# Last pass of a graph network layer: the h transposes and halves moved one tile ahead, in three engines' lists

## The chip, the cores and the metric

The kernel runs on one core of one Trainium2 chip. The metric is the device time of one execution in microseconds (us); lower is better. The engines are TensorE (PE; PEld is its weight load), VectorE (DVE), ScalarE (ACT), GpSimd (POOL) and SyncE (SP, which issues the transfers). Each works through its own list of instructions in order and waits on semaphores that the others raise.

## The reference

10000 nodes with 512 features, 2500 edges. The input is normalised by rows and goes through two branches, a graph convolution and a slice attention with 8 heads; their sum with x is the new x. Then comes a layer of experts:

```
xn = layer_norm(layernorm(x)) * ln_g + ln_b
probs = softmax(xn @ Wg);  top_p, top_i = top_k(probs, 2);  conf = top_p / sum(top_p)
h = gelu(xn @ W1[e] + b1[e])          # 8 experts, 32 hidden values each
o = h @ W2[e] + b2[e]
combined = sum over the two chosen experts of conf * o
x = x + layer_norm(xn_in + combined) * out_g + out_b
```

The change touches only how the products of this layer are ordered: `h` of a tile, weighted by the experts' shares, is transposed and multiplied by W2.

## The kernel before

Three passes run one after the other over 79 tiles of 128 rows (the last has 16). The first normalises and forms the products for the branches, the second sums the edges and the keys, and a part between them folds weights. The last pass, `third_pass` (from line 1351), does the attention's last product and the experts' layer, and stores the result. The change is in this pass alone.

Every engine's list in the last pass is written by `over_tiles` (line 81): for step s = ..., 0, 1, 2, ... it emits each stage of a list (offset, function) for tile s + offset, in the order of the list. So the lists themselves set the order; there is no planner. The middle steps are a loop unrolled 16 times, the first and last ones are written out.

TensorE's list (line 1505) in one step: `h_transposes` of tile s-5 (two 128x128 transposes into `ps_h`; for the first tile of a group of four also one of the shares, into `ps_c`), `first_layer` of s (13 matmuls of 264 columns into `ps_z`), `x2_transposes` of s+1 (4), `second_layer` of s-5 (7 matmuls of 512 columns into `ps_o`) and `attention` of s+7 (6 of 512 into `ps_a`).

After the first layer ScalarE makes `gelu` (L1620) and VectorE finds the two best experts: `best_two` (L1530) and, behind `low_x2`, `best_places` (L1536). Both free `ps_z`: the next first layer waits for `best_places`. Numbers for the choice and the norms are made by GpSimd for four tiles at once: `shares` (L1679, it begins with `c_gap` at L1686 and waits for the places of the group's last tile), `rstd1` (L1651, begins at L1659) and `rstd2` (L1722, begins at L1728, waits for ScalarE's `square2` at L1606 of the group's last tile). GpSimd also does two things for each tile: `weigh` (L1719: h times its shares; 128x256) and `offset` (L1743). Its list (line 1746) is `weigh` of s-4, `rstd2` of s-6, `offset` of s, `shares` of s, `rstd1` of s+6, where those for groups do something only when their tile closes a group.

`weigh` of a tile feeds `h_transposes`. Their result in PSUM is copied to 16 bits by ScalarE (`high_h`, L1640), VectorE subtracts that copy to get the rest (`low_h`, L1554), and the second layer multiplies both halves. `ps_h` is one buffer; the halves have two. VectorE adds the second layer to x2 with the sum of its row (`add_experts`, L1561), ScalarE squares that (`square2`), and `gain` (L1568) and `finish` (L1578) of tile s-10 make the output.

The lists are in the code below. In all of them a function waits for what it reads and for its buffer; `high_h`, `low_h` and `h_transposes` keep their waits.

Of the kernel before, what the change touches and what calls it, by code (L numbers as in the profile page):

```python
# [80 lines left out]
def over_tiles(eng, unroll, stages):  # L81


    ahead, behind = max(o for o, _ in stages), min(o for o, _ in stages)
    start = unroll * -(-(unroll - behind) // unroll)
    count = (TILES - 1 - ahead - start) // unroll

    def peeled(lo, hi):
        for s in range(lo, hi):
            for o, body in stages:  # L90
                if 0 <= s + o < TILES:
                    body(Tile(s + o))

    peeled(-ahead, start)
    with eng.Fori(0, count) as j:
        for c in range(unroll):
            for o, body in stages:
                body(Tile(start + c + o, unroll, j))
    peeled(start + count * unroll, TILES - behind)
# [1251 lines left out]
def third_pass(nc, keep, f, y_table, out):  # L1351

    with ExitStack() as st:
# [3 lines left out]
        X, Y, R, H, G = 16, Y_SLOTS, 2, 8, GROUP  # L1357
# [50 lines left out]
        def opens(t):  # L1408
            return t.base % G == 0
# [8 lines left out]
        with nc.Block() as block:  # L1418
            @block.sync
            def _(sp):  # L1420
                def load(t):
                    if t.base < Y and t.j is None:
                        return
                    if t.base >= Y:
                        sp.wait_ge(sem["x1_ok"], t.n + 1 - Y)
                    r = t.rows()
                    sp.dma_start(yb[0:r, t.slot(Y), :], y_table[bass.ds(t.n * P, r), :]
                                 ).then_inc(y_in[t.slot(Y)], 16)

                def store(t):  # L1430
                    r = t.rows()
                    sp.wait_ge(sem["o_ok"], t.n + 1)
                    sp.dma_start(out[bass.ds(t.n * P, r), :], ob[0:r, t.slot(R), :]
                                 ).then_inc(out_done[t.slot(R)], 16)

                over_tiles(sp, X, [(9, load), (-10, store)])
                for q in range(R):
                    sp.wait_ge(out_done[q], 16 * len(range(q, TILES, R)))

            @block.tensor  # L1440
            def _(pe):
                def attention(t):
                    b = t.slot(R)
                    if t.base >= R:
                        pe.wait_ge(sem["x1_ok"], t.n + 1 - R)
                    for c in range(2):
                        for n, (qs, ms) in enumerate(((keep.qT_hi, f.m_hi), (keep.qT_lo, f.m_hi),
                                                      (keep.qT_hi, f.m_lo))):
                            last = nc.tensor.matmul(ps_a[:, b, :], qs[:, t.n, c * P:(c + 1) * P], ms[:, c, :],  # L1449
                                                    start=(c == 0 and n == 0), stop=(c == 1 and n == 2))  # L1450
                    last.then_inc(sem["a_ps"], 1)

                def x2_transposes(t):
                    pe.wait_ge(sem["x2_ok"], t.n + 1)
                    if t.base >= 1:
                        pe.wait_ge(sem["xT_lo_ok"], t.n)
                    for k in range(KD):
                        last = nc.tensor.transpose(ps_x[:, k * P:(k + 1) * P],  # L1458
                                                   x2[:, t.slot(X), k * P:(k + 1) * P], keep.ident[:])
                    last.then_inc(sem["xT_ps"], 1)  # L1460

                def first_layer(t):
                    b = t.slot(R)
                    pe.wait_ge(sem["xT_lo_ok"], t.n + 1)
                    if t.base >= 1:
                        pe.wait_ge(sem["best_at_ok"], t.n)
                    nc.tensor.matmul(ps_z[:, 0:ZC], f.ones[:], f.zb16[:], start=True, stop=False)  # L1467
                    for k in range(KD):
                        for n, (xs, ws) in enumerate(((xT_hi, f.w1_hi), (xT_lo, f.w1_hi), (xT_hi, f.w1_lo))):
                            last = nc.tensor.matmul(ps_z[:, 0:ZC], xs[:, b, k * P:(k + 1) * P], ws[:, k, :],  # L1470
                                                    start=False, stop=(k == KD - 1 and n == 2))
                    last.then_inc(sem["z_ps"], 1)

                def h_transposes(t):
                    b = t.slot(R)
                    if opens(t):
                        g = t.uses(G)
                        pe.wait_ge(sem["conf3_ok"], g + 1)
                        if t.base >= G:
                            pe.wait_ge(sem["confT_ok"], g)  # L1480
                        nc.tensor.transpose(ps_c[:, 0:P], conf3[t.slot(R * G) // G].rearrange("p g a e -> p (g a e)"),
                                            f.ident16[:]).then_inc(sem["confT_ps"], 1)
                    pe.wait_ge(sem["h_ok"], t.n + 1)
                    if t.base >= 1:
                        pe.wait_ge(sem["hT_lo_ok"], t.n)
                    for c in range(2):
                        last = nc.tensor.transpose(ps_h[:, c * P:(c + 1) * P], hb[:, t.slot(H), c * P:(c + 1) * P],  # L1487
                                                   keep.ident[:])
                    last.then_inc(sem["hT_ps"], 1)

                def second_layer(t):
                    b = t.slot(R)
                    pe.wait_ge(sem["hT_lo_ok"], t.n + 1)
                    pe.wait_ge(sem["confT_ok"], t.uses(G) + 1)
                    if t.base >= R:
                        pe.wait_ge(sem["t_ok"], t.n + 1 - R)
                    nc.tensor.matmul(ps_o[:, b, :], confT[:, t.slot(R * G) // G, :], f.b2s[:, t.slot(G), :],  # L1497
                                     start=True, stop=False)
                    for c in range(2):
                        for n, (hs, ws) in enumerate(((hT_hi, f.w2_hi), (hT_lo, f.w2_hi), (hT_hi, f.w2_lo))):  # L1500
                            last = nc.tensor.matmul(ps_o[:, b, :], hs[:, b, c * P:(c + 1) * P], ws[:, c, :],  # L1501
                                                    start=False, stop=(c == 1 and n == 2))
                    last.then_inc(sem["o_ps"], 1)

                over_tiles(pe, X, [(-5, h_transposes), (0, first_layer), (1, x2_transposes), (-5, second_layer),
                                   (7, attention)])

            @block.vector
            def _(dve):
# [61 lines left out]
                def finish(t):  # L1571
# [4 lines left out]
                    if t.base >= R:  # L1576
# [1 line left out]
                    nc.vector.scalar_tensor_tensor(ob[:, b, :], x2[:, q, :], rs2[:, q:q + 1], x1[:, q, :],  # L1578
                                                   ALU.mult, ALU.add).then_inc(sem["o_ok"], 1)

                over_tiles(dve, X, [(-10, gain), (-5, low_h), (-10, finish), (6, add_attention), (0, best_two),
                                    (1, low_x2), (0, best_places), (-5, add_experts),
                                    (0, pick)])

            @block.scalar
            def _(act):
# [42 lines left out]
                def high_h(t):  # L1629
# [8 lines left out]
                    if t.base >= R:  # L1638
                        act.wait_ge(sem["o_ps"], t.n + 1 - R)
                    nc.scalar.activation(hT_hi[:, b, :], ps_h[:, 0:HC], ACT.Copy).then_inc(sem["hT_hi_ok"], 1)  # L1640

                over_tiles(act, X, [(-5, high_h), (-6, square2), (0, gelu), (1, high_x2), (6, square1), (0, tanh),
                                    (2, norm1)])

            @block.gpsimd
# [184 lines left out]
```

## Time and profile before

| | before |
|---|---|
| median of 3 runs | 1136.02 us (1135.9 to 1136.36) |
| profiled execution, its time | 1137.46 us |
| its span, first to last instruction | 1135.6 us |
| TensorE busy / VectorE / ScalarE / GpSimd | 91% / 77% / 55% / 49% of the span |
| mean granted TensorE clock | 0.966 |
| last pass | from 711 us to the end |

The profile is of one execution. Its page gives each engine's busy time, the span in 40 slices, the chain of waits that ended last, and the costliest groups of instructions by line. The trace behind it can be asked for a stretch: the timeline lists instructions by their start, with the idle time ahead of one in square brackets and what ended it; the stretch table gives busy time, the granted clock (1.00 is 2.4 GHz, 0.50 is 1.2 GHz) and the transfers' share. Matmuls overlap: one of 512 columns is listed with 0.38 us, while the next starts 0.22 us later. Names like `k_logits` are those of the memory in which many tiles of this pass lie, so the line tells more than the name.

### The profile page before, as it was taken

The page shows a single profiled execution, that of the slowest core. Times are in us where ns is not written, and L with a number is a line of the kernel's source. Part 1 is how long each engine was busy: PE and PEld are TensorE (multiplying, and loading weights), DVE is VectorE, ACT ScalarE, POOL GpSimd, SP SyncE. Part 2 cuts the span into 40 slices and gives each one's busy share as a digit, 9 for nine tenths or more (in the row PEclk, how much of TensorE's full clock was granted, in tenths as well). Part 3 has the DMA queues.
Part 4 walks back from the last instruction along what each step waited for, and adds up shares of the span by engine and source line. Part 5 has one row for each costly group of instructions (what it writes and reads, how often), then busy time and mean ns, then how long its engine had stood idle before and what let it go on. Part 6 is the DMA issues. An engine that isn't in the chain of part 4 may idle for free. (4 is left out here: it accounts for less than half of the span.)

```text
span 1135.6 us, 23910 instructions
## 1 busy us (share of the span) xinstructions
PE 1028.7 (91%) x6213; PEld 582.3 (51%) x6213; DVE 876.1 (77%) x2367; ACT 620.7 (55%) x1289; POOL 552.8 (49%) x983
## 2 busy tenths in 40 slices
PE   4199999999999999995999966899999999999983
PEld 3055555555555555552444433466666666666651
DVE  4579889898898988884445427458989988998987
ACT  2255444455454445543455523577777777777762
POOL 4033332333333333332444431368878887887893
PEclk9599999999999999997999988899999999999998
DMA  3245555555555555543988883213333333333112
GB/s 85 57 172 182 178 181 185 177 186 187 184 176 185 179 178 188 187 148 120 233 235 236 229 160 112 84 57 103 105 103 111 105 110 104 111 111 102 67 63 88
DMA packets 105451, 163.69 MB, mean 144 GB/s; under 512 B 23626, under 2 KB 28793, under 8 KB 105393
## 3 DMA queue, kind: packets, MB, share of 16 engines
q1 hardware_dynamic: 94704, 152.49, 41.8%
q0 software_dynamic: 5120, 10.50, 4.4%
q10 hardware_dynamic: 5568, 0.02, 0.3%
q8 instruction: 24, 0.39, 0.2%
q14 instruction: 35, 0.28, 0.1%
HBM read 75.41 MB, written 87.47 MB: 143 GB/s over the span
## 5 line engine op out<-in xcount | busy, mean ns | idle before, releaser
L747 PE MATMUL ap_h<-w_hi,a_xT 128*128 128x512 f16 x632 | 189.3, 381 | 1.1 <-ACT a_xT L712 1.1
L769 PE MATMUL ap_qk<-w_hi,a_xT 128*128 128x512 f16 x632 | 188.0, 379 | 0.0
L722 ACT ACTIVATE qT_hi<-ap_q 128x256 f32 (+1 forms) x79 | 30.3, 383 | 185.7 <-PE ap_q L781 185.7
L524 POOL TENSOR_TENSOR a_q<-a_q,a_total 128x256 f32<-128x256 f32 x79 | 48.4, 613 | 167.0 <-DVE a_total L625 167.0
L747 PE MATMUL ap_h<-w_lo,a_xT 128*128 128x512 f16 x316 | 120.4, 381 | 0.0
L769 PE MATMUL ap_qk<-w_lo,a_xT 128*128 128x512 f16 x316 | 119.8, 379 | 0.0
L1470 PE MATMUL cp_z<-k_logits 128*128 128x264 f16 x948 | 119.5, 276 | 0.0
L1501 PE MATMUL cp_o<-k_logits 128*128 128x512 f16 x474 | 115.2, 379 | 0.0
L1449 PE MATMUL cp_a<-k_logits,qT_hi 128*128 128x512 f16 x316 | 107.9, 385 | 7.2 <-PEq L1119 7.2
L1743 POOL TENSOR_TENSOR k_logits<-k_logits 128x512 f32<-128x512 f32 x79 | 108.4, 1373 | 1.6 <-ACT c_x L1590 1.5
L999 PE MATMUL bp_g<-b_x,b_k_hi 128*128 128x512 f16 (+1 forms) x316 | 95.9, 385 | 11.3 <-DVE b_k_lo L920 11.3
L747 PEld LDWEIGHTS ap_h<-w_hi,a_xT 128*128 128x128 f16 x632 | 62.0, 98 | 76.5 <-ACT a_xT L712 1.4
L1470 PEld LDWEIGHTS cp_z<-k_logits 128*128 128x128 f16 x948 | 92.7, 98 | 13.6
L681 DVE SCALAR_TENSOR_TENSOR a_x<-a_h,dinv,a_x 128x512 f32<-128x512 f32 x79 | 59.3, 751 | 44.1 <-ACT a_h L731 43.8
L515 POOL TENSOR_SCALAR a_var<-a_mv 128x1 f32<-128x1 f32 x79 | 17.2, 217 | 149.1 <-DVE a_mv L573 130.5
L769 PEld LDWEIGHTS ap_qk<-w_hi,a_xT 128*128 128x128 f16 x632 | 58.5, 98 | 56.0
L712 ACT ACTIVATE a_xT<-ap_x 128x1024 f16<-128x1024 f16 x79 | 80.8, 1022 | 1.9 <-PE ap_x L759 1.9
L1568 DVE SCALAR_TENSOR_TENSOR c_x<-c_x,c_mean,k_logits 128x512 f32<-128x512 f32 x79 | 80.3, 1017 | 1.8 <-POOL c_mean L1730 1.8
L705 ACT ACTIVATE a_x<-a_xn 128x512 f16<-128x512 f32 x79 | 49.7, 630 | 54.2 <-DVE a_xn L560 54.2
L920 DVE TENSOR_TENSOR b_k_lo<-b_k,b_k_hi 128x256 f16<-128x256 f32 (+1 forms) x79 | 33.4, 424 | 57.3 <-ACT b_k_hi L959 57.0
L1516 DVE SCALAR_TENSOR_TENSOR k_logits<-cp_a,m_unscale,c_y 128x512 f32<-128x512 f32 x79 | 59.2, 749 | 15.3 <-PE cp_a L1449 7.3
L1501 PEld LDWEIGHTS cp_o<-k_logits 128*128 128x128 f16 x474 | 46.4, 98 | 47.4
(264 smaller groups left out, 2509.0 us busy)
## 6 DMA issues: line engine op xcount, KB each, us to landing
a_x<-in_x SPq DMA_DIRECT2D x78, 256.0 KB, 2.8
x_table<-a_x SPq DMA_DIRECT2D x78, 256.0 KB, 3.0
h_table<-a_h SPq DMA_DIRECT2D x78, 256.0 KB, 2.1
y_table<-a_x SPq DMA_DIRECT2D x78, 256.0 KB, 2.0
b_x<-x_table SPq DMA_DIRECT2D x78, 256.0 KB, 3.9
c_y<-y_table SPq DMA_DIRECT2D x78, 256.0 KB, 2.7
out_x<-k_logits SPq DMA_DIRECT2D x78, 256.0 KB, 2.0
k_logits<-in_L_mix_W_in SPq DMA_DIRECT2D x2, 1024.0 KB, 7.0
```

The lines of the kernel that those rows point to most:

```text
L681: nc.vector.scalar_tensor_tensor(xb[:, t.slot(X), :], hb[:, t.slot(R), :], keep.dinv[:, bass.ds(t.n, 1)], xb[:, t.slot(X), :], ALU.mult, A ...
L705: nc.scalar.activation(x16[:, b, 0, :], xn[:], ACT.Copy).then_inc(x_hi_ok, 1)
L712: nc.scalar.activation(xT[:, b], ps_x[:, b], ACT.Copy).then_inc(xT_ok, 1)
L747: last = nc.tensor.matmul(ps_h[:, b, :], xT[:, b, half, k * P:(k + 1) * P], ws[:, k, D:2 * D], start=(k == 0 and n == 0), stop=(k == KD - ...
L769: last = nc.tensor.matmul(ps_qk[:, b, :], xT[:, b, half, k * P:(k + 1) * P], ws[:, k, 0:D], start=(k == 0 and n == 0), stop=(k == KD - 1 a ...
L999: last = nc.tensor.matmul(ps_g[:, c, :], ks[:, cols], part, start=(t.j is None and t.base == 0 and n == 0), stop=(t.j is None and t.base = ...
L1449: last = nc.tensor.matmul(ps_a[:, b, :], qs[:, t.n, c * P:(c + 1) * P], ms[:, c, :], start=(c == 0 and n == 0), stop=(c == 1 and n == 2))
L1470: last = nc.tensor.matmul(ps_z[:, 0:ZC], xs[:, b, k * P:(k + 1) * P], ws[:, k, :], start=False, stop=(k == KD - 1 and n == 2))
L1501: last = nc.tensor.matmul(ps_o[:, b, :], hs[:, b, c * P:(c + 1) * P], ws[:, c, :], start=False, stop=(c == 1 and n == 2))
L1516: nc.vector.scalar_tensor_tensor(x1[:, q, :], ps_a[:, b, :], f.m_unscale[:], yb[:, t.slot(Y), :], ALU.mult, ALU.add, accum_out=sum1[:, q:q ...
L1568: nc.vector.scalar_tensor_tensor(x2[:, q, :], x2[:, q, :], mean2[:, q:q + 1], f.gain[:], ALU.subtract, ALU.mult).then_inc(sem["gained_ok"], 1)
L1743: nc.gpsimd.tensor_tensor(x1[:, q, :], x1[:, q, :], f.offset[:], ALU.add).then_inc(sem["offset_ok"], 1)
```

## The change

The transposes of h and its two halves are made for tile s-4 in place of s-5, and stand at other places of the lists. On TensorE `h_transposes` goes from the head of a step to behind `x2_transposes`, ahead of `second_layer`. On VectorE `low_h` goes from between `gain` and `finish` to between `low_x2` and `best_places`, ahead of `add_experts`. On ScalarE `high_h` goes from the head to behind `high_x2`, ahead of `square1`. GpSimd's and SyncE's lists are as they were, and no function's body changes.

```diff
-                over_tiles(pe, X, [(-5, h_transposes), (0, first_layer), (1, x2_transposes), (-5, second_layer),
+                over_tiles(pe, X, [(0, first_layer), (1, x2_transposes), (-4, h_transposes), (-5, second_layer),
                                    (7, attention)])
...
-                over_tiles(dve, X, [(-10, gain), (-5, low_h), (-10, finish), (6, add_attention), (0, best_two),
-                                    (1, low_x2), (0, best_places), (-5, add_experts),
-                                    (0, pick)])
+                over_tiles(dve, X, [(-10, gain), (-10, finish), (6, add_attention), (0, best_two), (1, low_x2),
+                                    (-4, low_h), (0, best_places), (-5, add_experts), (0, pick)])
...
-                over_tiles(act, X, [(-5, high_h), (-6, square2), (0, gelu), (1, high_x2), (6, square1), (0, tanh),
+                over_tiles(act, X, [(-6, square2), (0, gelu), (1, high_x2), (-4, high_h), (6, square1), (0, tanh),
                                     (2, norm1)])
```

## Rows read from the trace of the kernel before

**Rows 1.** Stretch table: stretch, length, busy us of PE, PEld, DVE, ACT, POOL, clock, transfers.
```profile
758.79:1075.33 316.54, 316.49 (x2066) 207.29 (x2065) 283.49 (x717) 237.78 (x544) 258.02 (x448) 1.00 0.32 102
```

**Rows 2.** Chain of waits, 840 to 866 us: start, length, engine and line.
```profile
848.94 0.22 PE cp_h L1487 x2
849.16 0.11 PE cp_z L1467
...
851.06 0.22 PE cp_o L1497
...
852.57 1.29 PE cp_a L1449 x6
```

**Rows 3.** Timeline of GpSimd, 857 to 878 us: start, duration, line, operation.
```profile
857.75 0.20 POOL L1686 TENSOR_TENSOR c_gap<-k_logits 128x4 f32<-128x4 f32 x1 [0.67 <-DVE k_logits L1536]
...
861.29 0.61 POOL L1719 TENSOR_TENSOR k_logits<-k_logits 128x256 f32<-128x256 f32 x1
...
863.10 0.61 POOL L1719 TENSOR_TENSOR k_logits<-k_logits 128x256 f32<-128x256 f32 x1
865.27 0.34 POOL L1728 TENSOR_SCALAR c_var<-c_ssq 128x4 f32<-128x4 f32 x1 [1.56 <-ACT k_logits L1606]
...
872.28 0.62 POOL L1719 TENSOR_TENSOR k_logits<-k_logits 128x256 f32<-128x256 f32 x1
...
874.08 1.06 POOL L1719 TENSOR_TENSOR k_logits<-k_logits 128x256 f32<-128x256 f32 x1
...
877.49 0.20 POOL L1686 TENSOR_TENSOR c_gap<-k_logits 128x4 f32<-128x4 f32 x1 [0.67 <-DVE k_logits L1536]
```

**Rows 4.** Timeline of TensorE, h transposes of tiles 0 and 2 of that group.
```profile
863.60 0.39 PE L1487 MATMUL cp_h<-ident,k_logits 128*128 128x128 f32 x2
...
873.46 0.38 PE L1487 MATMUL cp_h<-ident,k_logits 128*128 128x128 f32 x2
```

**Rows 5.** Timeline, GpSimd and TensorE, the one period in which weigh came late.
```profile
912.51 0.61 POOL L1719 TENSOR_TENSOR k_logits<-k_logits 128x256 f32<-128x256 f32 x1
...
913.18 0.44 PE L1487 MATMUL cp_h<-ident,k_logits 128*128 128x128 f32 x2
913.46 0.28 PE L1467 MATMUL cp_z<-k_logits,ones 128*128 128x264 f16 x1
```

**Rows 6.** Timeline of the drain, four engines: from a second layer to rstd2.
```profile
1107.02 0.75 DVE L1561 SCALAR_TENSOR_TENSOR c_x<-cp_o,c_o_scale,c_x 128x512 f32<-128x512 f32 x1 [0.66 <-PE cp_o L1501]
...
1123.59 0.39 PE L1497 MATMUL cp_o<-k_logits 128*128 128x512 f16 x1 [1.64 <-DVE k_logits L1554]
...
1125.32 0.75 DVE L1561 SCALAR_TENSOR_TENSOR c_x<-cp_o,c_o_scale,c_x 128x512 f32<-128x512 f32 x1 [1.12 <-PE cp_o L1501]
...
1126.11 0.72 ACT L1606 ACTIVATE k_logits<-c_x,c_sum 128x512 f16<-128x512 f32 x1 [2.72 <-DVE c_x L1561]
...
1127.09 0.53 POOL L1728 TENSOR_SCALAR c_var<-c_ssq 128x4 f32<-128x4 f32 x1 [7.97 <-ACT k_logits L1606]
```

**Rows 7.** Timeline of the ramp: first layer of tile 3, and the first shares.
```profile
737.87 0.27 PE L1467 MATMUL cp_z<-k_logits,ones 128*128 128x264 f16 x1 [0.36 <-DVE k_logits L1536]
...
741.51 0.24 POOL L1686 TENSOR_TENSOR c_gap<-k_logits 128x4 f32<-128x4 f32 x1 [1.49 <-DVE k_logits L1536]
```

**Rows 8.** Timeline of VectorE, 853 to 859 us: gain, low_h, finish, the next gain.
```profile
853.28 1.64 DVE L1568 SCALAR_TENSOR_TENSOR c_x<-c_x,c_mean,k_logits 128x512 f32<-128x512 f32 x1
...
854.85 0.41 DVE L1554 TENSOR_TENSOR k_logits<-cp_h,k_logits 128x256 f16<-128x256 f32 x1
...
855.18 0.77 DVE L1578 SCALAR_TENSOR_TENSOR k_logits<-c_x,c_rs,k_logits 128x512 f32<-128x512 f32 x1
...
858.38 0.74 DVE L1568 SCALAR_TENSOR_TENSOR c_x<-c_x,c_mean,k_logits 128x512 f32<-128x512 f32 x1
```

**Rows 9.** Timeline of GpSimd, starts of shares for the second and the eighteenth group.
```profile
758.79 0.20 POOL L1686 TENSOR_TENSOR c_gap<-k_logits 128x4 f32<-128x4 f32 x1 [2.75 <-DVE k_logits L1536]
...
1075.33 0.20 POOL L1686 TENSOR_TENSOR c_gap<-k_logits 128x4 f32<-128x4 f32 x1 [0.67 <-DVE k_logits L1536]
```

**Rows 10.** Stretch table, three microseconds of the drain.
```profile
1106.00:1109.00 3.00, 1.23 (x8) 0.57 (x7) 2.23 (x9) 1.38 (x4) 2.43 (x5) 1.00 0.23 87
```

## The prediction

> **What bounds the kernel now.** I read the page's share of the span and its slices first (the last pass runs from about 711 us to the end, TensorE at 9 tenths or more for most of it), then the stretch table of the last pass, the chain of waits in one stretch of it, and GpSimd's timeline over one period of four tiles. Between the second and the last-but-one full group TensorE is busy 316.49 of 316.54 us at a granted clock of 1.00 [rows 1]. The chain of waits there holds TensorE alone, and the reader is to see that its pieces join without a gap: h transposes 0.22 (848.94), first layer and x2 transposes 851.06 - 849.16 = 1.90, second layer 852.57 - 851.06 = 1.51, attention 1.29, in sum 4.92 us a tile [rows 2]. Four tiles take 316.54 / 16 = 19.78 us [rows 1], and two starts of `shares` on GpSimd, once in four tiles, lie 877.49 - 857.75 = 19.74 apart [rows 3]. So in the steady part no wait is left that an earlier transpose could remove; only the ramp and the drain have any.
>
> GpSimd is the other side. Call tiles 0 to 3 by their place in the group, and a step s by its first layer's tile. GpSimd's list is: step 0 `weigh`, `offset`; step 1 `weigh`, `rstd2`, `offset`, `rstd1`; step 2 `weigh`, `offset`; step 3 `weigh`, `offset`, `shares`. In a period of 19.74 us it waits 0.67 before `shares` and 1.56 before `rstd2` [rows 3]. `weigh` of tile 2 stands behind `rstd1` and ends at 872.28 + 0.62 = 872.90; TensorE starts that tile's h transposes at 873.46 [rows 4]. The slack is 0.56 us. In one period it is gone: `weigh` starts at 912.51, ends at 913.13, and the transposes start at 913.18 [rows 5].
>
> **The change, part by part.** The numbers of instructions stay: per tile two transposes, one ScalarE copy, one VectorE subtraction, 79 times. Only places move, no DMA is issued elsewhere, and no queue of SyncE is passed.
>
> TensorE: the transposes of tile t move from the head of step t+5 to step t+4 behind the x2 transposes, ahead of second layer and attention, that is 1.51 + 1.29 = 2.80 us earlier against the rest [rows 2]. GpSimd's order is as before, so they now stand in the same step as the `weigh` that feeds them. Slack 0.56 - 2.80 is negative for tile 2. Tile 0: `weigh` ends at 861.29 + 0.61 = 861.90, the transposes started at 863.60 [rows 3, 4]; 1.70 - 2.80 is negative too. Tiles 1 and 3: `weigh` ends at 863.71 and 875.14 [rows 3], and their transposes stand one step of 4.92 behind those of tiles 0 and 2, at 868.52 and 878.38; slacks of 4.81 and 3.24 are enough. Behind the two waiting transposes are queued the second layer (VectorE's sum waits for it), the attention of s+7 and the next first layer.
>
> This closes a loop: `shares` → `weigh` 0 → transposes 0 → second layer of tile 3 → VectorE's sum → ScalarE's square → `rstd2` → `rstd1` → `weigh` 2 → transposes 2 → second layer, attention → first layer of tile 3 → best two → `shares`. Its length per four tiles:
> start of `shares` to start of `weigh` 0, 861.29 - 857.75 = 3.54; `weigh` 0.61 [rows 3]. Its end to the matmul behind the transposes: 913.46 - 913.13 = 0.33 [rows 5]. Second layer to the sum 1125.32 - 1123.59 = 1.73, sum to square 0.79, square to `rstd2` 0.98 [rows 6]; these three come from the drain, where each of them was the last to end. `rstd2` to `weigh` 2: 872.28 - 865.27 = 7.01; `weigh` 0.62 [rows 3]. Again 0.33, then 1.51 + 1.29 = 2.80 for second layer and attention [rows 2]. First layer of tile 3 to `shares`: in the ramp, with no subtraction for h and an idle VectorE, 741.51 - 737.87 = 3.64 [rows 7]; the change puts that subtraction between the one for x2 and the search for the places, 855.18 - 854.85 = 0.33 at the rate of the queue, 0.42 at most [rows 8]. I take 3.64 + 0.33 = 3.97.
> Sum: 3.54 + 0.61 + 0.33 + 1.73 + 0.79 + 0.98 + 7.01 + 0.62 + 0.33 + 2.80 + 3.97 = 22.71 us against 19.78: 2.93 more per group. TensorE's own work in it stays 4 × 4.92 = 19.7, so it stands still about 3 us of each period, ahead of transposes 0 and transposes 2.
>
> What lies beside it: between `weigh` 0 and `rstd2` GpSimd has 865.27 - 1.56 - 861.90 = 1.81 us of `offset` and `weigh` 1 [rows 3]; the loop's 0.33 + 1.73 + 0.79 + 0.98 = 3.83 is longer, so its wait grows from 1.56 to 2.02. Between `weigh` 2 and `shares` it has 877.49 - 0.67 - 872.90 = 3.92 of its own [rows 3], the loop 0.33 + 2.80 + 3.97 = 7.10; that wait grows from 0.67 to 3.2. ScalarE holds the copy of h behind the two waiting transposes, with square and norm for later tiles behind it; the x2 that norm makes is transposed in the next step, over 3 us later, and the square that `rstd1` needs stands in step 1, where nothing waits for `weigh`. I count them at nothing; were that square the last, the loop would grow by a few tenths. VectorE gets `finish`, which reads what `gain` wrote, straight behind `gain`; before, the subtraction lay between them. It is busy 283.49 of 316.54 us [rows 1], 17.7 a group, and so has 5 us of room in 22.71 for that wait. If the room failed, `finish` would still not be in the loop; the sums behind it in the list would be late.
>
> Bounds of one group's surcharge: below, only the wait at tile 2 closes the loop and `rstd2` finds its square ready: 22.71 - 2.02 = 20.69, +0.91. Above, the contended durations: three of the loop's GpSimd instructions at the price at which `weigh` stands in its slow form, 1.06 against 0.61, +0.45 each: 24.06, +4.28. I stay at +2.93, whose terms come from rows of the same instructions; the slow forms are in part in it already (the 0.74 us `gain` lies beside the 3.54 of `shares`).
>
> How often: `shares` starts at 758.79 (second group) and 1075.33 (eighteenth), 16 periods [rows 9]: 16 × 2.93 = 46.9. The first group (741.51 [rows 7] to 758.79, 17.28 us, without `rstd2`) pays between nothing and 22.71 - 17.28 = 5.4; I take 3. Behind 1075.33 the attention runs out; the two last groups, in which the loop is shorter by that, pay perhaps 2 together (at most twice 2.93, 6), while the drain wins: the last six sums, 1107.02 to 1125.32, 18.30 us, each wait for the transposes, the copy and the subtraction of their own step (the last second layer sat idle 1.64 us until the subtraction, its sum 1.12) [rows 6]. With these a step ahead, VectorE's durations for a step, 0.74 + 0.77 + 0.41 [rows 8] + 0.75 [rows 6] = 2.67, would set the five steps, 13.4, a gain of up to 4.9; but the first of them needs `weigh` of tile 75, which stands behind the last `shares` in GpSimd's list, so I take 2. The end is put at 0, between -5 and +6.
> Sum 46.9 + 3 + 0 = +50. The span is 1135.6 in a profiled execution of 1137.46, which is 1.4 above the median of 1136.02; I add the difference to the median: about 1186 us.
>
> **Port.** VectorE's `gain`, which reads two tensors in SBUF, takes 0.74 us at 858.38 and 1.64 at 853.28 where it meets GpSimd's `offset`, and `weigh` takes 1.06 instead of 0.61 at 874.08 [rows 3, 8]. The Trainium skill ("SBUF — State Buffer", section "Who interferes with whom") says that a VectorE instruction with two SBUF inputs contends with a GpSimd one that reads SBUF and that the one issued second is blocked for the other's whole duration. Both rows agree with it. By this rule `gain` and `finish` back to back could hold GpSimd longer than the pair parted by the subtraction, which is rival (b).
>
> **The rivals.**
> (a) Only half the loop closes, +0.91 a group: 16 × 0.91 + 3 = +18, 1154 us. For it: `rstd2` already has a wait of 1.56 that could absorb part. Against: the second layer of tile 3 stands behind transposes 0 in TensorE's list, so the square cannot come early.
> (b) GpSimd slowed by VectorE on the loop, +4.28 a group: 16 × 4.28 + 3 = +72, 1208 us. For it: `weigh` in 1.06 instead of 0.61 and `gain` in 1.64 instead of 0.74 [rows 3, 8]. Against: the longer the period, the more both engines idle, and the slow forms met in the old phase may go.
> (c) Faster: GpSimd runs further ahead than the trace shows, the loop stays under 19.76, and the drain's 4.9 is the whole effect: 1131 us. It decides where `weigh` 2 ends 2.80 - 0.56 = 2.24 us earlier than now; GpSimd's waits in a period, 0.67 + 1.56 [rows 3], are just that much, but both are waits for TensorE's own results, which do not come earlier.
> (d) Nothing: the moved order leaves each wait where it was, within 2.3 us of 1136. Only if ramp and drain cancelled and the loop did not bind.
> (e) The stalls lower TensorE's clock. From 1106 to 1109, in the drain, the engine works 1.23 of 3 us at a granted 1.00 [rows 10], far emptier than 19.7 of 22.7. A lowered clock would add more than (b); I give it no chance of its own apart from (b)'s.
>
> **How the numbers follow.** Forecast 0.76, (a) 0.09, (b) with (e) 0.08, (c) 0.04, (d) 0.03. A measurement of this kernel can tell 0.2%, 2.3 us, from no change. Slower: 0.93; same: 0.03; faster: 0.04. The forecast's own range is ±0.6 us a group (10 us) and the ends of ramp and drain, 1173 to 1199. The range reaches up to (b), and down half way to (a): 1164 to 1208.
>
> **What would show it.** Right: the starts of `shares` about 22.7 us apart; TensorE waiting for `weigh` ahead of the h transposes twice in four tiles, together 3 us; GpSimd waiting about 2 us for the square before `rstd2` and over 3 us for the best places before `shares`; the second layer never waiting for VectorE's subtraction; sums in the drain closer than 3.5 us. Wrong: a distance of 19.8, or a wait of TensorE at another line than the h transposes.

## The result and the profile after

The changed kernel takes 1198.45 us (median of 5 runs, 1198.04 to 1199.48) against 1136.02 for the kernel before: 1.0551 times as long (95% interval 1.0536 to 1.0567), 62.4 us more. The forecast was 1186, range 1164 to 1208. The profiled execution took 1199.48 us, with a span of 1197.7.

From here on line numbers are those of the changed kernel, in which everything behind VectorE's list stands one line higher: `weigh` is L1718, `shares` begins at L1685, `rstd1` at L1658, `rstd2` at L1727, its square is L1605, the copy of h L1639. TensorE's and VectorE's functions have kept theirs.

The stretch table of the last pass, from the second to the eighteenth start of `shares`, and of three pieces behind that (stretch, length, busy us of PE, PEld, DVE, ACT, POOL, granted clock, transfers); the last three rows are read further down:

```profile
762.51:1131.97 369.46, 325.60 (x2066) 205.88 (x2064) 277.02 (x717) 236.53 (x544) 245.66 (x449) 1.00 0.27 88
1158.00:1160.00 2.00, 2.00 (x8) 0.96 (x7) 0.51 (x2) 0.13 (x1) 0.32 (x1) 0.50 0.00 0
1168.00:1172.00 4.00, 0.00 (x0) 0.00 (x0) 2.10 (x5) 1.11 (x3) 3.09 (x9) 0.88 0.34 131
1172.00:1176.00 4.00, 3.68 (x11) 1.69 (x12) 0.42 (x1) 0.38 (x1) 1.41 (x3) 0.50 0.00 0
```

The first row answers [rows 1]: the same 16 periods, which took 316.54 us, take 369.46, so 23.09 each. TensorE, busy all but 0.05 us before, now stands idle 43.86 us of it, 2.74 a period; the other 9.1 of the 52.9 us are in its busy time (325.60 against 316.49 us for the same 2066 matmuls). VectorE, ScalarE and GpSimd are all busy a little less than before. No engine is the bound any more. Where the time went, in us of the span: the 16 periods +52.9; the first group, 762.51 - 742.31 = 20.20 against 17.28, +2.9; the start of the pass +0.8; from the eighteenth `shares` to the end 65.73 against 60.27, +5.5. Sum +62.1.

GpSimd's timeline over one period, in answer to [rows 3] (start, duration, line, tile; in brackets the idle time ahead and what ended it):

```profile
807.60 0.20 POOL L1685 TENSOR_TENSOR c_gap<-k_logits 128x4 f32<-128x4 f32 x1 [4.09 <-DVE k_logits L1536]
...
811.32 0.62 POOL L1718 TENSOR_TENSOR k_logits<-k_logits 128x256 f32<-128x256 f32 x1
...
815.74 0.52 POOL L1727 TENSOR_SCALAR c_var<-c_ssq 128x4 f32<-128x4 f32 x1 [2.01 <-ACT k_logits L1605]
...
819.93 1.95 POOL L1665 TENSOR_TENSOR c_rs<-c_base,powers 128x8 f32<-128x8 f32 x1
...
822.90 0.61 POOL L1718 TENSOR_TENSOR k_logits<-k_logits 128x256 f32<-128x256 f32 x1
...
830.63 0.20 POOL L1685 TENSOR_TENSOR c_gap<-k_logits 128x4 f32<-128x4 f32 x1 [4.09 <-DVE k_logits L1536]
```

And TensorE's instructions in the same period that had to wait, in answer to [rows 4]:

```profile
811.41 0.23 PE L1481 MATMUL cp_c<-ident,k_logits 128*128 128x128 f16 x1 [0.81 <-POOL k_logits L1711]
811.99 0.44 PE L1487 MATMUL cp_h<-ident,k_logits 128*128 128x128 f32 x2 [0.34 <-ACT k_logits L1634]
823.57 0.44 PE L1487 MATMUL cp_h<-ident,k_logits 128*128 128x128 f32 x2 [1.52 <-POOL k_logits L1718]
```

The two views are to be read together. TensorE stops at two places, at tile 0 (first for the transpose of the shares, L1481, which is part of the same function, then for h) and at tile 2, 1.15 + 1.52 us. GpSimd stops at two places, 2.01 and 4.09 us. And each stop of one ends with something the other made just then: 811.32 + 0.62 = 811.94 is the end of `weigh` 0, TensorE goes on at 811.99; 823.51 is the end of `weigh` 2, it goes on at 823.57. (The row at 811.99 names ScalarE's copy of the shares, L1634, which ends beside `weigh` 0; in the code the h transposes wait for `weigh` and only for the copy of the group before.) That mutual pattern, with none of the engines full, is what a closed loop looks like.

### The profile page after: what moved, and what is told of

It is laid out like the page before. It is cut to its first block and busy times, and to the rows that moved or that the text cites. A ratio compares the mean times of both kernels' runs of the same rounds, so it can differ in the third digit from the quotient of the medians.

```text
span 1197.7 us, 23910 instructions
## 1 busy us (share of the span) xinstructions
PE 1042.2 (87%) x6213; PEld 582.9 (49%) x6213; DVE 869.8 (73%) x2367; ACT 619.8 (52%) x1289; POOL 537.8 (45%) x983
## 5 line engine op out<-in xcount | busy, mean ns | idle before, releaser
L1501 PE MATMUL cp_o<-k_logits 128*128 128x512 f16 x474 | 118.0, 386 | 0.0
L1742 POOL TENSOR_TENSOR k_logits<-k_logits 128x512 f32<-128x512 f32 x79 | 101.1, 1281 | 1.6 <-ACT c_x L1589 1.5
L1605 ACT ACTIVATE k_logits<-c_x,c_sum 128x512 f16<-128x512 f32 x79 | 56.7, 718 | 38.3 <-DVE c_x L1561 38.2
L1561 DVE SCALAR_TENSOR_TENSOR c_x<-cp_o,c_o_scale,c_x 128x512 f32<-128x512 f32 x79 | 59.3, 750 | 23.1 <-PE cp_o L1501 23.1
L1619 ACT ACTIVATE k_logits<-cp_z,z_unscale 128x256 f32<-128x256 f32 x79 | 37.4, 473 | 74.4 <-PE cp_z L1470 74.4
```

Source lines behind the costliest of these rows:

```text
L1561: nc.vector.scalar_tensor_tensor(x2[:, q, :], ps_o[:, b, :], o_scale[:, q:q + 1], x2[:, q, :], ALU.mult, ALU.add, accum_out=sum2[:, q:q + ...
L1605: nc.scalar.activation(square[:, 1], x2[:, q, :], ACT.Square, bias=sum2[:, q:q + 1], scale=-float(D), accum_out=ssq2[:, q:q + 1]).then_inc ...
L1742: nc.gpsimd.tensor_tensor(x1[:, q, :], x1[:, q, :], f.offset[:], ALU.add).then_inc(sem["offset_ok"], 1)
```

## The experiments

Times are medians; ratios are to runs of the kernel before on the same chip, with a 95% interval. "Period" is the distance of two starts of `shares`.

**1. The new place on TensorE undone, the two others kept.**

```diff
-  over_tiles(pe, X, [(0, first_layer), (1, x2_transposes), (-4, h_transposes), (-5, second_layer),
+  over_tiles(pe, X, [(-5, h_transposes), (0, first_layer), (1, x2_transposes), (-5, second_layer),
```

> TensorE's list as before the change, VectorE's and ScalarE's as after it. Theory L (the loss is the loop that the place of the h transposes on TensorE closes with GpSimd's weigh): the waits of TensorE for weigh go. Instead the search for the best places, which now stands behind the subtraction of h, comes 1.5 us after the transposes at the head of the step, and the next first layer waits for it: about 1.35 us a tile, a group near 25 us, 1236 us in all, with TensorE idle at the first layer, not at the transposes. Theory V (the loss of 62 us is made by VectorE's and ScalarE's new order, wherever TensorE has the transposes): unchanged near 1198 us.

Measured 1241.04 us, one execution, against 1135.98. The table of waits between 800 and 1100 us (who waited for whom, total us, times, longest):

```profile
ACT k_logits L1639 <- PE cp_h L1487: 90.5, 36, 3.0
...
PE cp_z L1467 <- DVE k_logits L1536: 55.1, 47, 1.2
...
PE cp_h L1487 <- POOL k_logits L1718: 1.6, 5, 0.3
```

TensorE's waits for `weigh` are down to 1.6 us in 300. In their place it pays the second row, at the first layer of every tile, because the places of the best experts now wait behind `low_h`, and the next first layer waits for the places. The three edits belong together: here the copy and the subtraction moved ahead with their producer left behind are worse than all three moved.

**2. VectorE's subtraction alone put back to the end of its list.**

```diff
-  (-4, low_h), (0, best_places), (-5, add_experts), (0, pick)]
+  (0, best_places), (-5, add_experts), (0, pick), (-4, low_h)]
```

> The change, with VectorE's subtraction of h moved to the end of its list, behind the experts' sum and the pick. Theory L: the loop is shorter only by the subtraction ahead of the best places, 0.33 us a group: near 1193 us, a group 22.8 us, TensorE still waits for weigh twice in four tiles. Theory V: without the subtraction ahead of the places and the sum the time goes back to 1136 to 1145 us.

1197.79 us, ratio 1.0547 (1.0522 to 1.0572), no different from the change. As long as TensorE's list is the change's, VectorE's is not the cause. The wait ahead of `shares` fell from 4.09 to 3.76 us, just the 0.33 of the subtraction that had stood ahead of the search, and most periods are 22.87 instead of 23.03; but half of the gain was eaten by GpSimd's power in `rstd1` (2.12 us, as it now starts 0.59 us before the end of a `gain`; 1.95 in the change, 0.41 before the end of one). Some periods are longer, the longest with 24.90 us, in which the clock reads 0.50 from 913 to 916 us.

**3. On TensorE the transposes behind the second layer.**

```diff
-  (-4, h_transposes), (-5, second_layer),
+  (-5, second_layer), (-4, h_transposes),
```

> The change, with TensorE's h transposes of tile s-4 put behind the second layer of s-5 in place of ahead of it (1.51 us later in the step); VectorE's and ScalarE's lists as in the change. Theory L: the second layer of tile 3 no longer waits for weigh of tile 0, and weigh of tile 2 has only the attention to wait for; best places come 1 us later. The loop is 3.59 + 0.62 + 1.81 + 7.45 + 0.62 + 0.40 + 1.29 + 4.95 = 20.7 us at most, 20.2 at the faster durations of GpSimd: 1142 to 1155 us, 1148 taken. Theory V: 1190 us or more.

1189.23 us, ratio 1.0466 (1.0443 to 1.0489). My theory, that this alone opens the loop, missed by 41 us. VectorE's timeline shows the second link, `low_h` and behind it the sum that `rstd2` needs:

```profile
902.18 0.42 DVE L1554 TENSOR_TENSOR k_logits<-cp_h,k_logits 128x256 f16<-128x256 f32 x1 [1.58 <-ACT k_logits L1639]
902.52 0.08 DVE L1536 MATCH_VALUE_LOAD k_logits<-k_logits,cp_z 128x8 f32 x1
902.59 0.17 DVE L1536 FIND_INDEX8 k_logits<-k_logits,cp_z 128x8 uint32<-128x8 f32 x1
902.67 0.73 DVE L1561 SCALAR_TENSOR_TENSOR c_x<-cp_o,c_o_scale,c_x 128x512 f32<-128x512 f32 x1
```

The second layer no longer waits for `weigh` 0 (which ends at 901.23), but its sum stands behind a subtraction that does. `rstd2` starts 3.19 us after `weigh` 0 instead of 3.80, no earlier.

**4. GpSimd's weigh one step earlier, behind `shares`; nothing else.**

```diff
-  over_tiles(pool, X, [(-4, weigh), (-6, rstd2), (0, offset), (0, shares), (6, rstd1)])
+  over_tiles(pool, X, [(-6, rstd2), (0, offset), (0, shares), (-3, weigh), (6, rstd1)])
```

> The change, with GpSimd's weigh made one step earlier (tile s-3) and put behind offset and shares and ahead of rstd1, so that weigh of tile 2 no longer stands behind rstd1. Theory L: the wait at tile 2 goes, the one at tile 0 stays, since shares must come first: a loop of 3.59 + 0.62 + 0.40 + 2.81 + 2 x 4.92 + 3.98 = 21.2 us a group, 1163 us. If tile 0's wait costs nothing: 1136 to 1140. Theory V: unchanged near 1198 us.

1168.88 us, ratio 1.0295 (1.0269 to 1.0322), period 21.55. Some 6 us over what was expected, but in the way that was expected: `weigh` 2 is free of `rstd1`, and of TensorE's waits only that of tile 0 is left:

```profile
PE cp_c L1481 <- POOL k_logits L1711: 14.9, 14, 1.3
```

So half of the loss hung on `weigh` 2, and a second loop, `shares` to `weigh` 0 and back, holds the rest.

**5. Experiments 2 and 3 together.** The diff is that of both.

> TensorE's transposes behind the second layer as in the run that had 1189 us, and VectorE's subtraction of h at the end of its list. Theory L2 (the loop has a second link that theory L left out: in VectorE's list the experts' sum stands behind the subtraction, so the sum of tile 3, and with it rstd2, waits for weigh of tile 0 even where the second layer does not): without that link the loop is 3.85 + 0.61 + 2.2 + 7.0 to 7.45 + 0.62 + 0.35 + 1.29 + 3.65 = 19.6 to 20.0 us a group against TensorE's 19.78: 1133 to 1142 us, 1138 taken. Theory L without that link: only the 0.33 us of the best places go, about 1184 us.

1174.22 us, ratio 1.0319 (1.0291 to 1.0347), period 21.97. Missed by 36 us. With two links open, ScalarE's timeline shows a third:

```profile
853.09 0.38 ACT L1639 ACTIVATE k_logits<-cp_h 128x256 f16<-128x256 f32 x1 [0.49 <-PE cp_h L1487]
853.37 0.71 ACT L1597 ACTIVATE k_logits<-k_logits,c_sum 128x512 f16<-128x512 f32 x1
...
854.08 0.80 ACT L1589 ACTIVATE c_x<-k_logits,c_shift,c_rs 128x512 f32<-128x512 f32 x1
854.78 0.71 ACT L1605 ACTIVATE k_logits<-c_x,c_sum 128x512 f16<-128x512 f32 x1
```

The copy of h waits for the transposes of tile 0, and `square1`, `norm1` and the `square2` of the group's last tile (the first operation of the next step) stand behind it, so `rstd2` at 855.75 still comes 3.19 after `weigh` 0 ended. A step later `square1`, again behind the copy of h, is late for `rstd1`, which waits 0.57 us.

**6. The kernel before with weigh one step earlier**, as in experiment 4.

> The kernel before, with GpSimd's weigh of tile s-3 behind shares in place of tile s-4 at the head. The steady part is bound by TensorE alone and stays at 19.78 us a group. In the drain the waits of TensorE for weigh, 2.26, 0.47, 0.34 and 0.72 us, go: 1132 to 1134 us. If what waits there is GpSimd's whole work and not its order: 1136.

1137.55 us against 1137.79, ratio 0.9999 (0.9982 to 1.0015). It gains nothing: in the kernel before TensorE stood idle only 0.05 us in the steady part, and the period stayed at 19.76. The few us I expected in the drain did not come either.

**7. Experiments 3, 2 and 4 together.**

> Transposes one tile ahead but behind the second layer, the subtraction of h at the end of VectorE's list, and GpSimd's weigh of tile s-3 behind shares. Theory L2: no link of the loop is left: weigh of tile 2 does not stand behind rstd1, weigh of tile 0 ends 7.9 us after the first layer of tile 3 starts, its transposes are reached after 8.3. Steady part 19.78 us a group as before the change, drain shorter by 3 to 6 us: 1130 to 1134 us. If VectorE's or ScalarE's place of the h halves costs anything by itself, more than 1136.

1147.62 us, ratio 1.0094 (1.0072 to 1.0117), period 20.40. Far better than the change, but not the 1130 to 1134 expected: in nearly every period the transposes of tile 0 still wait (at 844.14, 0.34 us, behind the transpose of the shares). In that period `shares` to `weigh` 0 takes 3.99 us instead of 3.54; 0.24 of it is the wait for ScalarE's hyperbolic tangent (0.73 instead of 0.49), which stands behind a `square1` that stood behind the copy of h.

**8. The offset on 64 columns.** Most of the addition of `out_b` is left out.

```diff
-  nc.gpsimd.tensor_tensor(x1[:, q, :], x1[:, q, :], f.offset[:], ALU.add
+  nc.gpsimd.tensor_tensor(x1[:, q, 0:64], x1[:, q, 0:64], f.offset[:, 0:64], ALU.add
```

> The change, with GpSimd's offset done on 64 of 512 columns, so that most of out_b is left out of the result. Theory L2: one offset (1.27 us, 0.3 then) stands in the loop between rstd2 and rstd1, the others beside it: 0.97 us a group less, 16 groups and the ends: near 1182 us. If GpSimd's total work set the time, three more offsets a group would count: near 1140 us. If TensorE's or VectorE's order alone set it: 1198 us.

1195.19 us, ratio 1.0505 (1.0477 to 1.0534). That is nearer to the rival in which TensorE's or VectorE's order alone sets the time (1198) than to the 1182 expected: 0.95 us was taken out between `rstd2` and `rstd1`, and nearly nothing came back.

```profile
891.13 0.32 POOL L1742 TENSOR_TENSOR k_logits<-k_logits 128x64 f32<-128x64 f32 x1
892.32 0.19 POOL L1658 TENSOR_SCALAR c_base<-c_ssq 128x4 f32<-128x4 f32 x1 [0.86 <-ACT k_logits L1597]
```

The room turned into a wait of `rstd1` for ScalarE's `square1`: `rstd2` to `rstd1` takes 892.32 - 889.16 = 3.16 us here and 819.07 - 815.74 = 3.33 in the change. So a branch beside GpSimd's, through TensorE's attention and first layer and ScalarE's list, is only some 0.2 us shorter. The loop has two strands there, and shortening one is no test; experiment 12 lengthens GpSimd's strand instead.

**9. All three orders as the data need them.** Experiment 5, and the copy of h last on ScalarE.

```diff
-  over_tiles(act, X, [(-6, square2), (0, gelu), (1, high_x2), (-4, high_h), (6, square1), (0, tanh),
-                      (2, norm1)])
+  over_tiles(act, X, [(-6, square2), (0, gelu), (1, high_x2), (6, square1), (0, tanh),
+                      (2, norm1), (-4, high_h)])
```

> The change with three edits: transposes of h behind the second layer, low_h at the end of VectorE's list, high_h at the end of ScalarE's. Theory L3 (the loop is kept closed by three lists in turn: TensorE's second layer behind the transposes of tile 0, VectorE's sum behind low_h, ScalarE's squares behind high_h): rstd2 comes 0.75 us earlier after weigh of tile 0 than with two edits and rstd1 about 1.0 us earlier, so a period of about 21.0 instead of 21.97 us, 16 x -1.0: 1158 us (1150 to 1164). Rival: ScalarE's place of high_h costs nothing, 1174 us as with two edits.

1155.20 us, ratio 1.0171 (1.0143 to 1.0198), period 21.04 in most cases. As expected: the third link was worth 0.93 us a group.

**10. The same with weigh one step earlier.**

> The same three edits and GpSimd's weigh a step earlier, behind shares. L3: with the third list free too, weigh of tile 2 no longer stands behind rstd1 and nothing of the loop is as long as TensorE's own 19.7 us: 1138 us (1133 to 1142), no difference from the kernel before or nearly. Rival: 1148 us as with weigh earlier and ScalarE's list as the change has it.

1144.61 us, ratio 1.0079 (1.0063 to 1.0095), period 20.3. That is 6 us over what I expected, and as a ratio no different from experiment 7 (1.0094, and the intervals overlap). The chain of waits over the end of a period (start, length, piece):

```profile
852.16 1.68 POOL c_rs L1665
...
853.90 0.21 POOL c_shift L1667
...
854.14 0.02 ACT c_x L1589
...
854.86 0.37 ACT k_logits L1639
...
855.25 0.04 DVE k_logits L1554
...
855.60 1.09 DVE c_x L1568
...
856.71 1.00 DVE k_logits L1578
...
857.84 0.09 DVE k_logits L1516
...
859.50 0.21 POOL c_gap L1685
```

The last edit made a new link. The copy of h now stands behind `norm1` (L1589), which waits for `rstd1`'s result; VectorE's subtraction waits for the copy, and `gain`, `finish`, the attention's sum and the best experts stand behind the subtraction. So `rstd1` holds up `shares` through two lists in which the copy and the subtraction are only passing by.

**11. The copy and the subtraction last, TensorE as the change has it.**

> The change with low_h at the end of VectorE's list and high_h at the end of ScalarE's; TensorE's list stays the change's (transposes of h ahead of the second layer). If TensorE's place alone holds the loop closed, the two other orders give no more than low_h alone did: 1196 us (1190 to 1200), period 22.7 to 23.0. Rival: the places in VectorE's and ScalarE's lists carry the loop each by itself, 1165 to 1180.

1197.43 us, ratio 1.0542 (1.0514 to 1.0570), period 22.9 to 23.1 mostly. As long as TensorE keeps the transposes ahead of the second layer, the two other orders are worth nothing.

**12. A second power in `rstd2`.**

```diff
...
+  nc.gpsimd.tensor_tensor(spare[:], var2[:], f.powers[:, 0, :], ALU.pow
+                          ).then_inc(sem["spare_ok"], 1)
+  pool.wait_ge(sem["spare_ok"], g + 1)
```

> The change, with the power of rstd2 computed a second time into a spare tile, between rstd2 and the next offset on GpSimd (1.04 us in the trace of the change, about 1.1 with the wait for its end). Theory L: it stands on the loop, so each of some 17 groups grows by it one to one: 1198 + 17 x 1.1 = 1217 us (1213 to 1222), and GpSimd's wait ahead of shares stays at 4.1 us. Rival: GpSimd is idle over half the time and waits 4.1 us ahead of shares and 2.0 ahead of rstd2 in a group, which swallows it: 1198 (1196 to 1201).

1243.42 us, ratio 1.0933 (1.0903 to 1.0963). GpSimd, idle over half of the span, swallowed nothing, which tells against the rival; but 45 us is far more than the 19 expected. Two things make it up. In the six of 16 periods in which the clock holds at 1.00, the period is 24.4 to 24.9 us. In one of 24.65, against 23.03 in the change, the 1.62 are the 1.01 of the power, 0.07 for its end, and some 0.85 for `rstd1`'s first operations, which start while VectorE's `gain` and `finish` run (0.52 and 0.71 us instead of 0.19 each), less 0.28 for its power, which no longer does (1.67 instead of 1.95). The other ten periods have 25.0 to 27.5 us. The stretch table through one of them:

```profile
853.00:856.00 3.00, 0.39 (x3) 0.36 (x4) 0.69 (x1) 0.09 (x1) 2.75 (x7) 1.00 0.47 136
856.00:859.00 3.00, 3.00 (x11) 1.14 (x9) 1.34 (x6) 1.79 (x4) 2.57 (x3) 0.63 0.00 0
859.00:862.00 3.00, 3.00 (x20) 1.88 (x18) 2.17 (x4) 0.81 (x2) 0.00 (x0) 0.80 0.24 85
```

TensorE stands nearly still from 853 to 856, waiting for `weigh` 2, and is then granted 0.63 and 0.80 of its clock while it works through what had waited. Its timeline in the period before, where the clock held, and in this one (in this run lines stand one higher):

```profile
830.95 0.44 PE L1488 MATMUL cp_h<-ident,k_logits 128*128 128x128 f32 x2 [3.15 <-POOL k_logits L1719]
...
831.44 1.46 PE L1502 MATMUL cp_o<-k_logits 128*128 128x512 f16 x6
...
855.61 0.44 PE L1488 MATMUL cp_h<-ident,k_logits 128*128 128x128 f32 x2 [3.15 <-POOL k_logits L1719]
...
856.10 2.10 PE L1502 MATMUL cp_o<-k_logits 128*128 128x512 f16 x6
```

After the same stop of 3.15 us the second layer takes 1.46 us in the one and 2.10 in the other, so in such periods the stall is paid a second time, at the clock. An estimate from the six others, whose mean is 24.60: 16 x (24.60 - 23.09) = 24 us belong to the loop, the remaining 20 or so to the clock.

## What of the prediction held, step by step, and what did not

**The bound and the closing of the loop: right.** Both slacks turned into waits of TensorE, at tiles 0 and 2 and nowhere else, and none at tiles 1 and 3. TensorE stands idle 2.74 us a period, "about 3" was predicted. GpSimd waits 2.01 us ahead of `rstd2` (2.02 predicted), which tells against rival (a), and 4.09 ahead of `shares`. There 3.2 was worked out: the loop's side of it is 7.12 as foreseen, but GpSimd's own work beside it fell from 3.92 to 3.03, since `weigh` 3 and the `offset` behind it no longer stand in their slow forms. The second layer never waits for the subtraction. Experiment 12 shows that work put on the loop is not swallowed by GpSimd's idle time, and 4 that freeing `weigh` 2 alone takes away about half of the loss.

**The terms.** Of the period shown above: `shares` to `weigh` 0 3.72 (3.54 taken), `weigh` 0.62, its end to `rstd2` 3.80 (3.83), `rstd2` to `weigh` 2 7.16 (7.01), `weigh` 0.61, its end to `shares` 7.12 (7.10), in sum 23.03 against 22.71. Over all 16 periods, by the same rows of each, the four terms are 3.59, 3.83, 7.33 and 7.11. Those that go through TensorE, VectorE and ScalarE, though taken from ramp and drain, came out within 0.03 us. Mis-sized was `rstd2` to `weigh` 2, all on GpSimd: 7.33 (7.14 to 7.92) where I had taken 7.01 from a period of the kernel before, in which its mean is 7.07. The groups of GpSimd's instructions by line over the 16 periods (busy us, mean ns of one, idle before), of the kernel before:

```profile
L1666 POOL TENSOR_TENSOR c_rs<-c_base,powers 128x8 f32<-128x8 f32 x16 | 27.1, 1692 | 1.3
...
L1659 POOL TENSOR_SCALAR c_base<-c_ssq 128x4 f32<-128x4 f32 x16 | 8.5, 530 | 1.3
...
L1728 POOL TENSOR_SCALAR c_var<-c_ssq 128x4 f32<-128x4 f32 x16 | 5.3, 330 | 22.6 <-ACT k_logits L1606 22.6
...
L1663 POOL TENSOR_SCALAR c_down<-c_sum 128x4 f32<-128x4 f32 x16 | 3.6, 228 | 1.3
```

and of the kernel after:

```profile
L1665 POOL TENSOR_TENSOR c_rs<-c_base,powers 128x8 f32<-128x8 f32 x16 | 29.8, 1862 | 1.3
...
L1727 POOL TENSOR_SCALAR c_var<-c_ssq 128x4 f32<-128x4 f32 x16 | 8.1, 505 | 32.5 <-ACT k_logits L1605 32.5
L1662 POOL TENSOR_SCALAR c_down<-c_sum 128x4 f32<-128x4 f32 x16 | 7.4, 460 | 1.3
...
L1658 POOL TENSOR_SCALAR c_base<-c_ssq 128x4 f32<-128x4 f32 x16 | 3.1, 194 | 1.5 <-ACT k_logits L1597 0.2
```

Four operations of the term changed: +0.17, +0.18, +0.23 and -0.34 us, in sum +0.24, which is nearly the 0.26 between the means of the term. These are the same instructions on the same few columns; what differs is where they start against VectorE's `gain` and `finish`. One that starts while such an instruction runs is stretched by a good part of what is left of it: in the period above the power starts at 819.93, 0.41 us before the end of a `gain` from 819.57, and takes 1.95 us, and at 911.79 `c_down` (L1662) starts 0.70 us before the end of a `gain` and takes 0.78 instead of 0.23. One that starts first is not stretched: at 849.84 in the kernel before the power takes its 1.67 us with a `finish` from 849.95 wholly beside it. Where both start within 0.04 us, as `c_down` at 819.61, the rows do not tell which was first, and it takes 0.23. Rival (b), GpSimd slowed by VectorE, was thus at work at a fraction of its price. The Trainium skill ("SBUF — State Buffer", section "Who interferes with whom") says that a VectorE instruction with two SBUF inputs contends with a GpSimd one that reads SBUF, that the port pair they share is an exclusive lock, and that the order of issue decides who is blocked. The trace agrees, as the 1.95 and 1.67 us of the power show (`gain` and `finish` read two tiles each). Off the loop the meetings became rarer: the mean of `gain` fell from 1054 to 782 ns, that of `weigh` from 756 to 616.

**The periods' sum** is therefore 52.9 instead of 46.9. The first group cost 2.9 where I took 3, which is luck: it was a choice between 0 and 5.4. No miss cancels another: 6.0 us in the periods, 5.5 at the end and 0.8 at the start all lie on the slow side.

**The end: wrong.** I put it at 0, between -5 and +6; it is +5.5. The two last full groups, 20.26 and 15.74 us against 19.06 and 12.63, cost 4.3 where I took 2. And the drain, which I let gain 2, lost 1.2. I had seen that its first transposes need the `weigh` of tile 75 behind the last `shares`, but not what stops here do to the clock, nor that there is another. TensorE's timeline:

```profile
1156.00 0.23 PE L1481 MATMUL cp_c<-ident,k_logits 128*128 128x128 f16 x1 [1.65 <-POOL k_logits L1711]
...
1157.07 2.43 PE L1501 MATMUL cp_o<-k_logits 128*128 128x512 f16 x6
...
1159.51 2.16 PE L1470 MATMUL cp_z<-k_logits 128*128 128x264 f16 x12
...
1165.98 1.46 PE L1501 MATMUL cp_o<-k_logits 128*128 128x512 f16 x6
1172.32 0.69 PE L1487 MATMUL cp_h<-ident,k_logits 128*128 128x128 f32 x2 [4.88 <-POOL k_logits L1718]
...
1173.22 2.77 PE L1501 MATMUL cp_o<-k_logits 128*128 128x512 f16 x6
...
1176.74 2.02 PE L1501 MATMUL cp_o<-k_logits 128*128 128x512 f16 x6
...
1183.22 0.43 PE L1487 MATMUL cp_h<-ident,k_logits 128*128 128x128 f32 x2 [2.57 <-POOL k_logits L1718]
```

In the last full group it stands still for 1.65 us, and then a second layer takes 2.43 us instead of 1.46 and a first layer 2.16 instead of 1.51; in the drain it stands still for 4.88 us, and then two second layers take 2.77 and 2.02. The granted clock is 0.50 in both places (the second and the last row of the stretch table). These four groups alone make 0.97 + 0.65 + 1.31 + 0.56 = 3.5 of the 5.5 us; that is an estimate, as not each of them need be waited for in full. The other stop, of 2.57 us, is for the `weigh` of tile 78, which stands behind `rstd2` in GpSimd's list as `weigh` 2 does in the loop. The sums of the drain lie 2.78, 2.46, 3.93 and 2.13 us apart, behind a first gap of 8.21, so the sign "closer than 3.5" held for three of the four, and the drain is longer all the same.

The lowered clock is rival (e), to which I had given no chance of its own. In the steady part it is absent (1.00 throughout, with stops of up to 2.28 us), in the last full group and in the drain it is there. My row for it [rows 10] showed the clock staying up in a drain that was emptier on the whole.

**Counted at nothing, and found.** I held ScalarE's and VectorE's lists to be harmless, and for the change that is right: experiments 2 and 11 move them and the time stays. But experiments 3, 5 and 9 show both to be links behind TensorE's, each of which closes the loop by itself once the one ahead of it is open. A version with all of them open, and `weigh` earlier, comes within 0.8% of the kernel before and none beats it: since TensorE was busy 316.49 of 316.54 us there, an earlier transpose had nothing to gain. What keeps the best version 0.5 us a period above it is, by its chain of waits, the link that the ninth edit made; no version with that one removed as well was run.

## What to carry to other kernels

Before a stage is moved ahead in the list of a busy engine, its slack is what counts: the time between the end of its producer and its own start, tile by tile, and not the wait it might save. If the move is longer than the slack, follow the new wait round through everything that stands behind it in each in-order list until it comes back; if the sum of that loop is longer than the busiest engine's own work, it is the new period, however idle the engines are. Here the sum came out at 22.71 and the period at 23.09 us. Undoing one place was no cure here, since the moved producer, its copy and its subtraction hold up their neighbours in three lists, and each has to be opened.

## What the hardware showed that I had not expected

A stop of TensorE can be followed by a lower clock and so cost more than its length, and in these runs its length does not tell whether it is. The granted clock read 0.50 for some microseconds after a stop of 4.88 us (the drain of the change), but also after one of 1.65 (its last full group) and one of 1.91 (experiment 2, at 912 us). It stayed at 1.00 after stops of 2.28 and 2.57 us (the steady part and the drain of the change), after the stops of up to 1.2 us at every tile in experiment 1, and in experiment 12 after six of sixteen stops of about 3 us. What decides between them the runs do not show.

Small GpSimd operations are stretched as well as large ones where they start while VectorE's `gain` or `finish` runs: 0.19 to 0.71 us for one on 4 columns (experiment 12), 0.23 to 0.46 in the mean for another in the change.
